# Chunk 0's experts and routing by batch halves, the first half ahead of its attention's end, with fp32 up products of 128 columns

**Profile.** The page is one execution under the profiler, slowest core; times in us unless marked ns, Lnnn a source line. Parts: engine busy times, 40 slices in busy tenths (PEclk is TensorE's granted clock), DMA queues, the critical chain, the costliest instruction groups (busy, mean ns, idle before and its releaser), DMA issues.

```text
span 160.6 us, 4030 instructions
## 1 busy us (share of the span) xinstructions
PE 152.4 (95%) x1233; PEld 147.8 (92%) x1233; DVE 113.5 (71%) x486; ACT 98.5 (61%) x247; POOL 64.8 (40%) x163
## 2 busy tenths in 40 slices
PE   7988999999999999999999999999999999999970
PEld 7967678999999999999999999999999999999970
DVE  2589689789879848974799469845897486566451
ACT  3133875955883998558947793779365945842420
POOL 7307854406818781426060705451425407003002
PEclk9999999999999999999999999999999999999999
DMA  3439910000000000000010001010000010100101
GB/s 83 125 80 327 288 36 0 0 0 8 0 2 4 0 0 14 25 0 0 2 37 0 2 6 33 0 37 0 0 0 6 2 33 4 33 0 0 39 0 33
DMA packets 8453, 5.05 MB, mean 31 GB/s; under 512 B 1640, under 2 KB 7920, under 8 KB 8432
## 3 DMA queue, kind: packets, MB, share of 16 engines
q1 hardware_dynamic: 8224, 4.73, 10.5%
q10 hardware_dynamic: 144, 0.07, 0.1%
q0 software_dynamic: 64, 0.00, 0.0%
HBM read 3.74 MB, written 1.05 MB: 30 GB/s over the span
## 4 chain that ended last, share of the span: by engine, by line
PE 87%; DVE 5%; POOL 3%; issue 2%; POOLq 1%; DVEq 0%
PE D L762 35%; PE Z L748 8%; PE Z L750 8%; PE Z L749 8%; PE KR L593 7%; PE AT L593 5%; PE QK L593 3%; PE D L597 3%; PE TV L593 2%; PE Z L739 1%; PE Z L740 1%; PE Z L743 1%; PE AT L590 1%; POOL rstd L259 1%; DVE csum L914 1%
## 5 line engine op out<-in xcount | busy, mean ns | idle before, releaser
L762 PE MATMUL D<-w_sb,hid 128*128 128x128 f32 x504 | 66.1, 276 | 0.0
L762 PEld LDWEIGHTS D<-w_sb,hid 128*128 128x128 f32 x504 | 61.6, 191 | 0.3
L553 ACT ACTIVATE hid<-Z 128x512 f32<-128x512 f32 x64 | 37.9, 594 | 32.2 <-PE D L762 25.0
L1078 DVE SCALAR_TENSOR_TENSOR res<-D,gates,res 128x128 f32<-128x128 f32 x126 | 38.3, 345 | 20.7 <-PE D L762 19.3
L748 PE MATMUL Z<-x_hi,w_hi 128*128 128x256 f32 x112 | 36.7, 328 | 0.0
L750 PE MATMUL Z<-x_hi,w_lo 128*128 128x256 f32 x112 | 31.5, 281 | 0.0
L749 PE MATMUL Z<-x_lo,w_hi 128*128 128x256 f32 x112 | 31.5, 281 | 0.0
L259 POOL TENSOR_TENSOR rstd<-var_eps,neg_half 128x2 f32<-128x2 f32 (+1 forms) x32 | 25.0, 781 | 3.6 <-POOL var_eps L293 1.6
L293 POOL TENSOR_SCALAR var_eps<-moments 128x2 f32<-128x2 f32 x36 | 7.1, 198 | 37.5 <-DVE moments L816 26.6
L749 PEld LDWEIGHTS Z<-x_lo,w_hi 128*128 128x128 f32 x112 | 21.3, 190 | 0.2
L748 PEld LDWEIGHTS Z<-x_hi,w_hi 128*128 128x128 f32 x112 | 21.2, 189 | 0.3
(11 more groups left out here) (132 smaller groups left out, 260.5 us busy)
## 6 DMA issues: line engine op xcount, KB each, us to landing
x_rows<-in_L_attn_x SPq DMA_DIRECT2D x8, 128.0 KB, 3.0
w_sb<-in_L_ffn_w SPq DMA_DIRECT2D x1, 1024.0 KB, 6.4
out<-res SPq DMA_DIRECT2D x7, 128.0 KB, 1.8
att_w<-in_L_ffn_in_proj_w SPq DMA_DIRECT2D x1, 192.0 KB
mix_w<-in_L_attn_Wk SPq DMA_DIRECT2D x1, 64.0 KB, 2.2
mix_w<-in_L_attn_Wv SPq DMA_DIRECT2D x1, 64.0 KB, 2.3
mix_w<-in_L_attn_Wr SPq DMA_DIRECT2D x1, 64.0 KB, 2.2
mix_w<-in_L_attn_Wo SPq DMA_DIRECT2D x1, 64.0 KB, 2.2
```

The lines of the kernel that those rows point to most:

```text
L553: nc.scalar.activation(hid[:, k % HG, :, :].rearrange("p t n -> p (t n)"), Z[k % 2][:, :], ACT.Gelu).then_inc(hid_set, 1)
L762: last = nc.tensor.matmul(D[k % 2][:, b * P:(b + 1) * P], hid[:, k % HG, t, b * P:(b + 1) * P], w2_sb[:, e, t, :], start=(t == 0), stop=(t ...
L1078: last = dve.scalar_tensor_tensor(out=res[:, c, b, :], in0=D[k % 2][:, b * P:(b + 1) * P], scalar=gates[:, c, b, e:e + 1], in1=res[:, c, b ...
```

**Old kernel.**

| what | value |
| --- | --- |
| time, median of 3 runs | 162.32 us (162.09 to 162.35) |
| profiled execution | 162.35 us |
| its span in the profile | 160.6 us |
| TensorE products (PE) | 152.4 us busy, 95% of the span |
| VectorE (DVE) | 113.5 us, 71% |
| ScalarE (ACT) | 98.5 us, 61% |
| GpSimd (POOL) | 64.8 us, 40% |

**Task.**

```python
# part 1: a mixing layer over time, then a layer norm
xn  = layernorm(x) * gamma + beta
k, v, r = xn @ Wk.T, xn @ Wv.T, xn @ Wr.T
kv  = k * v
csum = cumsum(kv * sigmoid(decay) ** t)             # over the 1,024 steps
wkv = sigmoid(first) * kv + sigmoid(decay) * shifted(csum)
x   = layernorm(x + (sigmoid(r) * wkv) @ Wo.T)
# part 2: attention over the two batch rows of each step, 16 heads, causal:
# batch row 0 sees only itself, batch row 1 sees both
hn  = layernorm(x) * ln1_w + ln1_b
x1  = x + attention(hn) @ out_proj.T + out_b
# part 3: 8 experts, the best 2 of each row, 128 -> 256 -> 128
hn2 = layernorm(x1) * ln2_w + ln2_b
gates = best two of softmax(hn2 @ router.T), the others zero
y   = sum over e of (gelu(hn2 @ w1[e]) * gates[e]) @ w2[e]
out = layernorm(x1 + y)
```

**Patch.** Chunk 0's second norm, transpose, routing and experts are done for batch row 0 and then for batch row 1, so the experts have 72 steps in place of 64 (16 half steps for chunk 0, then 56 whole ones). x1 of chunk 0 is made by two fused operations per half from u_rows, the value projection and the folded bias, in place of xp + bias on GpSimd and an add on VectorE. Batch row 0's x1 is read by its norm before row 1's attention product has come in. The half experts' up products are plain fp32, two products of 128 columns, so chunk 0 has no split of x into high and low parts. Routing functions take an index r from 0 to 8, of which 0 and 1 are chunk 0's halves. The orders of all five streams are new; their beginnings are shown for TensorE and VectorE. On GpSimd, wkv_ins(1) stands directly behind shift1(0), ahead of variance0(2), where it was behind xb_rows(0) and rstd0(3).

```diff
-            def high_x_first():
-                act.wait_ge(hn2_turned_first, 1)
-                affine(x_hi[:, 0, :], D[0][:, 0:N], LN2W, LN2B).then_inc(x_hi_set, 1)
...
+            def gelu_half(s):
+                act.wait_ge(z_made, s + 1)
+                wait(act, down_done, s - HG + 1)
+                nc.scalar.activation(hid[:, s % HG, :, 0:P], Z[s % 2][:, 0:N].rearrange("p (t n) -> p t n", t=FT),
+                                     ACT.Gelu).then_inc(hid_set, 1)
...
+            def turn_hn_first(b):
+                if b == 0:
+                    pe.wait_ge(value_out_set, 1)
+                pe.wait_ge(hn_first_set, b + 1)
+                turn((Z[0], QK)[b][:, 0:P], hn[:, 0, b, :]).then_inc(hn_turned_first[b], 1)
...
+            def make_o_first():
+                pe.wait_ge(value_out_set, 1)
+                pe.wait_ge(att_b_set, 1)
+                pe.wait_ge(hnT_first_set[0], 1)
+                project(Z[1][:, 0:P], hnT[:, 0, 0, :], value_out_wT[:, :]).then_inc(o_first_made, 1)
+
+            def make_q_first():
+                pe.wait_ge(att_wT_set, 1)
+                pe.wait_ge(hnT_first_set[1], 1)
+                project(QK[:, 0:TB], att_wT[:, 0, :], hnT[:, 0, 2, :]).then_inc(q_made, 1)
...
+            def turn_hn2_half(b):
+                pe.wait_ge(hn2_half_set, b + 1)
+                if b == 0:
+                    pe.wait_ge(rout_wT_set, 1)
+                turn((D[0], AT)[b][:, b * P:(b + 1) * P], hn2[:, 0, b, :]).then_inc(hn2_turned_half[b], 1)
...
+            def up_half(s):
+                e, b = s % E, s // E
+                if s == 0:
+                    pe.wait_ge(ld_w1, 16)
+                    pe.wait_ge(x1_begun, 1)
+                wait(pe, hid_set, s - 1)
+                pe.wait_ge(hn2T_half_set, b + 1)
+                for t in range(FT):
+                    last = project(Z[s % 2][:, t * P:(t + 1) * P], w1_sb[:, e, t * P:(t + 1) * P], hn2T[:, 0, b * P:(b + 1) * P])
+                last.then_inc(z_made, 1)
+
+            def down_half(s):
+                e = s % E
+                if s == 0:
+                    pe.wait_ge(ld_w2, 16)
+                    pe.wait_ge(logits_set, 1)
+                pe.wait_ge(hid_set, s + 1)
+                wait(pe, y_set, s - 1)
+                for t in range(FT):
+                    last = nc.tensor.matmul(D[s % 2][:, 0:P], hid[:, s % HG, t, 0:P], w2_sb[:, e, t, :], start=(t == 0),
+                                            stop=(t == FT - 1))
+                last.then_inc(down_done, 1)
...
             begin_busy(10); turn_mix_weights(); turn_xn(0); keep_busy(2); make_k(0); make_v(0); turn_att_weights()
-            make_r(0); turn_rout_weights(); fold_value_out(); keep_busy(5); make_mix(0); fold_att_bias()
-            keep_busy(7); turn_xn(1); keep_busy(1); turn_hn(0); make_k(1); make_v(1); make_qo(0); make_kv(0)
-            keep_busy(1); make_score(0); make_r(1); turn_xn(2); make_att(0); keep_busy(5); make_v(2); keep_busy(2)
-            make_mix(1); turn_hn2(0); make_k(2); make_logits(0); make_r(2); up(0); up(1); turn_xn(3); up(2); up(3)
-            down(0); turn_hn(1); down(1); make_qo(1); make_mix(2); make_kv(1); up(4); make_score(1); up(5); up(6)
...
+            make_r(0); turn_rout_weights(); fold_value_out(); keep_busy(5); make_mix(0); turn_xn(1); fold_att_bias()
+            keep_busy(1); make_v(1); make_k(1); keep_busy(1); make_r(1); turn_hn_first(0); turn_hn_first(1)
+            make_o_first(); make_q_first(); make_kv(0); keep_busy(1); make_score(0); keep_busy(1); turn_xn(2)
+            make_att(0); turn_hn2_half(0); make_v(2); make_mix(1); make_logits(0); up_half(0); up_half(1); make_k(2)
+            up_half(2); down_half(0); up_half(3); up_half(4); make_r(2); down_half(1); turn_xn(3); up_half(5)
+            up_half(6); turn_hn(1); down_half(2); turn_hn2_half(1); down_half(3); up_half(7); make_logits(1)
...
+            def x1_terms(b):
+                dve.wait_ge(shift_set[1], 1)
+                dve.wait_ge(att_b_set, 1)
+                dve.wait_ge(o_first_made, 1)
+                dve.scalar_tensor_tensor(out=x1_term[:, b, :], in0=Z[1][:, 0:P], scalar=shift[:, 1, 0, 1, b:b + 1],
+                                         in1=att_b_rows[:, :], op0=ALU.add, op1=ALU.add).then_inc(x1_term_set, 1)
+
+            def x1_first(b):
+                dve.wait_ge(x1_term_set, b + 1)
+                dve.scalar_tensor_tensor(out=x1[:, 0, b, :], in0=u_rows[:, 0, b, :], scalar=rstd[:, 1, 0, 1, b:b + 1],
+                                         in1=x1_term[:, b, :], op0=ALU.mult, op1=ALU.add).then_inc((x1_first_set, x1_begun)[b], 1)
...
+            def variance2_half(b):
+                dve.wait_ge(ln2_moments[b], 1)
+                dve.tensor_scalar(var_eps[:, 2, 0, 0, b:b + 1], moments[:, 2, 0, b, 1:2], 1.0, EPS, ALU.mult,
+                                  ALU.add).then_inc(var2_half[b], 1)
+
+            def hn2_half(b):
+                dve.wait_ge(rstd2_half_set[b], 1)
+                dve.tensor_scalar(hn2[:, 0, b, :], x1[:, 0, b, :], moments[:, 2, 0, b, 0:1], rstd[:, 2, 0, 0, b:b + 1],
+                                  ALU.subtract, ALU.mult).then_inc(hn2_half_set, 1)
+
+            def hn2T_half(b):
                 dve.wait_ge(ld_cols, 7 * 16)
-                dve.wait_ge(hn2_turned, 1)
-                dve.tensor_scalar(hn2T[:, 0, :], AT[:, 0:N], LN2W, LN2B, ALU.mult, ALU.add).then_inc(hn2T_first_set, 1)
+                dve.wait_ge(hn2_turned_half[b], 1)
+                dve.tensor_scalar(hn2T[:, 0, b * P:(b + 1) * P], (D[0], AT)[b][:, b * P:(b + 1) * P], LN2W, LN2B, ALU.mult,
+                                  ALU.add).then_inc(hn2T_half_set, 1)
...
+            def add_half(s):
+                e, b = s % E, s // E
+                dve.wait_ge(down_done, s + 1)
+                if e == 0:
+                    dve.wait_ge(res_set, 1)
+                    dve.wait_ge(gates_set, b + 1)
+                else:
+                    dve.wait_ge(y_set, s)
+                dve.scalar_tensor_tensor(out=res[:, 0, b, :], in0=D[s % 2][:, 0:P], scalar=gates[:, 0, b, e:e + 1],
+                                         in1=res[:, 0, b, :], op0=ALU.mult, op1=ALU.add).then_inc(y_set, 1)
...
-            sigmoid_end(); xnT_first(); decay_begin(); decay_double(1); decay_double(2); stats0(1); kv_product(0)
-            wkv_in_first(); scan(0); wkv_sum(0); mix_gated(0); decay_double(3); moments0(1); decay_double(4)
-            u_sum(0); stats1(0); moments1(0); variance1_first(); variance1_second(); att_bias_rows()
-            decay_double(5); stats0(2); hn_first(); moments0(2); stats0(3); moments0(3); hd_cols(0); qk_product(0)
-            kv_product(1); x1_begin(0); stats2_of(0, 0); pv_product(0); moments2_of(0, 0); scan(1); x1_end(0)
-            stats2_of(0, 1); moments2_of(0, 1); variance2_first(); wkv_sum(1); mix_gated(1); hn2_first(); low_w1(0)
-            u_sum(1); hn2T_first(); stats1(1); low_x(0); moments1(1); low_w1(1); low_w1(2); low_w1(3); kv_product(2)
...
+            sigmoid_end(); xnT_first(); decay_begin(); stats0(1); decay_double(1); decay_double(2); kv_product(0)
+            moments0(1); wkv_in_first(); scan(0); wkv_sum(0); mix_gated(0); decay_double(3); decay_double(4)
+            u_sum(0); stats1(0); moments1(0); decay_double(5); variance1_first(); variance1_second()
+            att_bias_rows(); stats0(2); kv_product(1); hn_first(0); hn_first(1); moments0(2); stats0(3); moments0(3)
+            hd_cols(0); x1_terms(0); x1_first(0); stats2_of(0, 0); qk_product(0); moments2_of(0, 0)
+            variance2_half(0); scan(1); pv_product(0); wkv_sum(1); hn2_half(0); mix_gated(1); x1_terms(1)
+            hn2T_half(0); x1_first(1); x1_end(0); stats2_of(0, 1); moments2_of(0, 1); u_sum(1); route_top(0)
+            stats1(1); moments1(1); soft_rec(0); soft_exp(0); route_mark(0); soft_sum(0); soft_kept(0)
+            soft_inverse(0); gates_of(0); variance2_half(1); low_w1(0); add_half(0); kv_product(2); low_w1(1)
```

More of the change, by code:

```diff
@@ L29, in build @@
     HG = 4
+    STEPS = (NC + 1) * E
     R = 2
@@ L253, in to_rstd @@
             def to_rstd(c, n, kinds=1):
-                if c == 0 and n < 3:
+                if c == 0 and n < 2:
                     pool.wait_ge(consts_set, 2)
@@ L280, in rstd1_second, with rstd2_half @@
                 pool.tensor_tensor(rstd[:, 1, 0, 1], var_eps[:, 1, 0, 1], neg_half[:, 1], ALU.pow).then_inc(rstd1_both, 1)
+            def rstd2_half(b):
+                pool.wait_ge(var2_half[b], 1)
+                pool.tensor_tensor(rstd[:, 2, 0, 0, b:b + 1], var_eps[:, 2, 0, 0, b:b + 1], neg_half[:, 0, b:b + 1],
+                                   ALU.pow).then_inc(rstd2_half_set[b], 1)
             def rstd2(c):
+                assert c > 0
                 if c >= R:
-                    pool.wait_ge(hn2_first_set, 1)
+                    pool.wait_ge(hn2_half_set, 2)
                 wait(pool, hn2_set, c - R)
@@ L394, in _ @@
[L394 to L398, removed]
```

(104 more changed lines are left out.)

345 lines of the change are left out of this document (146 added, 199 removed).

**Predicted.** Time was taken as the start of TensorE's dense stretch plus the work behind it: 3.3 - 1.2 - 1.4 + 0.3 = 1.0 us less, 0.2 of it kept for stalls, giving 161.5 us, range 159.8 to 162.9.

**Outcome.** New time over old: 1.0037, so close to no change.

| | kernel before | changed kernel |
| --- | --- | --- |
| median | 161.93 us (161.51 to 162.35, 16 runs) | 162.38 us (162.16 to 162.98, 16 runs) |
| profiled execution | 162.35 us, span 160.6 | 162.38 us, span 160.7 |
| ratio | | 1.0037, 95% interval 1.0025 to 1.0049 |

The changed kernel is slower by 0.37%, 0.45 us by the medians. With more runs the kernel before came out at 161.93 us, not the 162.32 known at the forecast; its profiled execution is one of its long ones, 0.4 us above its median, while that of the changed kernel is at its median. So the two traces, of nearly one length, are read for where time went, and the size of the difference is taken from the medians.

A forecast was written before the change was run, and what follows sets the result against it.

The forecast's parts named there:

- TensorE never rests behind the first expert: TensorE from 26.60 us to the last experts: always busy, so time is that stretch's start plus the work left.
- The first expert begins at 22.7, 3.3 us earlier: Chain on VectorE, GpSimd and ScalarE ahead of the experts: shortened for the first batch half, first half expert at 22.7.
- 1.2 us of work moves behind the start: TensorE: chunk 2's k and r projections and the second half's logits and transpose now stand among the experts, about 1.2 us.
- The fp32 up products cost 1.4 us: Chunk 0's up products on TensorE: 0.89 us per expert against 0.72, over eight experts 1.4 us more.
- Stalls cost 0.2 us: Chunk 0's stage: 0.2 us of the gain kept back for stalls, as busy VectorE gets the routing twice.
- One pair of transposes is saved, 0.2 us: Transposes: the change needs one pair fewer, saving 0.2 us.
- The tail's statistics overlap, 0.1 us less: End of the kernel: the statistics of one half overlap, saving 0.1 us.
- The way to slower: Half gates late behind VectorE's queue, down products stall; two stalls of a microsecond make 163.2 us; slower overall given 0.20.

**Why the prediction was wrong.**

The changed kernel took 162.38 us against 161.93. The main cause of the missing gain: the change starts the experts 4.33 us earlier and hands all of it back on TensorE and behind it. Of it 1.17 us is work that moved behind the start, 1.40 us is lost in chunk 0's stage to its dearer fp32 products, 1.53 us in gaps that the new order opens between TensorE's products in the chunks 1 to 6, and 0.26 us in the tail. The four add up to 4.36. The first two were foreseen; the last two were not, and they turn a gain into none.

- *TensorE never rests behind the first expert, so the time is the start of this stretch plus its work.* Right in that the start counts: with 1.1 us of idle products put ahead of the first expert, the changed kernel took 163.32 us in place of 162.38. But the stretch also has gaps between products, 1.0 us before and 2.5 us after the change, and these the forecast took as staying.
- *The first expert begins at 22.7, 3.3 us earlier.* Right in kind, 1.0 us too small: it began at 21.72. The first half's x1 came at 17.48 us on VectorE, 0.5 us sooner than the forecast's 18.0, and the rest was won between it and the expert.
- *1.2 us of work moves behind the start.* Right: 1.17 us.
- *The fp32 up products cost 1.4 us.* Right for the changed kernel: its 64 records of 0.112 us are 7.17 us where the 48 fp32r products at 0.119 were 5.71, and chunk 0's stage loses 1.40 us (1.6 when the start of the kernel before is put at 26.24, behind the product that still ran at its first record). Put alone into the kernel before, such products cost less: 162.48 us against 161.87, 0.6 us more, and 0.9 in the trace, as 0.26 us of small waits between the six short products went away with them. The Trainium skill, FP8 and Floating Point Precision, section TensorE Precision Notes, gives true fp32 as four passes through the array. The trace agrees: an fp32 product of 128 columns takes 0.224 us (two records), 1.75 ns for a column, and an fp32r product of 256 columns 0.119 us, 0.46 ns for a column, 3.8 times less.
- *Stalls cost 0.2 us.* This step failed. The forecast looked for stalls in chunk 0's stage and took the chunks behind it as unchanged, though the diff gives all five engines new lists to the very end. At like progress the lead shrank from 1.76 us at chunk 1's first expert to 0.23 at chunk 7's, 1.53 us lost. Three runs say what this is. It is no lack of supply from an early start: with the start put off by 1.1 us of idle products, the same stretch loses 1.55 us, and the longest wait, for chunk 3's attention, stays 0.54 us long from start to start. It is a matter of the order: with the order of the kernel before put back behind chunk 1's first expert, the distance to the kernel before stays at the same 0.26 us from chunk 3 to the end, though that kernel took 163.04 us, as the place where the two orders meet stalls by 2.2 us. And it is not one misplaced product: with the two longest waits swapped away, 0.5 us in all, the kernel took 162.20 us, only 0.18 less, its dense stretch was 0.06 us shorter, and a new wait for GpSimd's norm chain came 5 us later.
- *One pair of transposes is saved, 0.2 us.* Right: the changed kernel has two such records of 0.11 us fewer.
- *The tail's statistics overlap, 0.1 us less.* Wrong in sign. VectorE holds the second addition behind the first half's statistics, which wait for the first addition; from the last down product to the moments it takes 1.58 us in place of 1.32. With the tail put back the changed kernel took 162.16 us, 0.22 less.
- *The way to slower: the gates come late and the down products stall, 163.2 us.* This did not happen; the first half's gates were made at 24.41 us and the third down product of chunk 0 ran at 27.44 without idle time ahead of it. The slowness came from elsewhere and was smaller.
- The base: the forecast of 161.5 us was 0.8 us under the 162.32 it knew. The median over more runs is 161.93, so 0.4 us of the distance was never there to win.

Put together: 1.0 us more at the start than forecast, and on the other side 1.3 us more of gaps in the later chunks and 0.4 in the tail. That turns a forecast gain of 0.8 us into the nothing that the two traces show (160.6 and 160.7 us). The medians differ by 0.45 us, as the profiled execution of the kernel before was 0.4 us longer than its median; where a median execution of it is shorter, no trace shows. The start of the first expert varies by itself: counted from the first product of ones, from 20.4 to 21.0 us over five traces with the changed kernel's beginning. Which event makes single executions longer stays open.

**What to carry to other kernels.**

Where one engine is saturated from a point on, an earlier start is worth exactly what is left after the work that moved behind it, the dearer instructions that made it possible, and every gap that the reordered rest adds; keep a ledger at equal progress, chunk by chunk, in place of comparing ends. A diff that rewrites the order of all engines to the end is priced to the end, also where the operations are the same. And an interleaving that makes an in-order engine wait for its own result with ready work behind it, as in the tail, costs what it waits.

**What the runs showed of the hardware that was not expected.**

- The first fp32r product behind an fp32 one has a record that starts early, and no time is lost or won by it. Behind a 256-column record it starts 0.03 us later and its own successor 0.31 later (nine times from 44 us on in the kernel before), 0.34 together, what the spacings of the two make. Behind a 128-column one it is 0.03 and 0.20, 0.23 together, again the two spacings (0.112 and 0.119). Such a start is a marker 0.19 or 0.08 us too early.
- An 8-column fp32 product of the logits takes nearly as long as a 128-column one. From the first of their four records to the next product it is 0.37 us (at 41.84 us in the kernel before), but that product's successor follows it by 0.19 in place of 0.11. Together that is 0.45, or 0.11 for a record. With 0.11 in place of the ledger's 0.09 the lead at chunk 3 would be 0.96 us and not 0.87; no other moves by more than 0.05.
- The profile's matmul rows showed TensorE 100% busy in 26.60 to 44.00 us in both kernels; the added gaps of about 0.1 us are hidden under the pipelined durations and only show in the distances of the starts. In the kernel before, for one, a record at 31.88 us has its successor 0.21 later in place of 0.11.
- The mean granted clock of the changed kernel is 0.996, but it is 1.00 (2.4 GHz) in every stretch until 158 us and 0.73 in the mean only from 158.00 to 160.70, where it falls to the lower level (1.2 GHz); TensorE's last product had ended at 155.5. It is no part of the loss.
